# Eight-core macaron block: router first, small results in PSUM, attention scores as block-diagonal split products

### What is the reference?

```python
x = x + 0.5 * moe(layernorm(x)); x = x + attn(layernorm(x)); x = x + 0.5 * moe(layernorm(x))

def moe(x):                      # 32 experts, d_ff 96, top 8 of 32
    p = softmax(x @ gate.T); top, idx = top_k(p, 8); w = top / sum(top)
    prim, sec = idx[:, :4], idx[:, 4:]
    cand = sim[sec[:, :, None], prim[:, None, :]]        # sim with ones on its diagonal
    new_sec = where(max(cand) < 0.5, sec, prim[argmax(cand)])
    combine = sum(one_hot([prim, new_sec]) * w)
    return sum_e(silu(g_e) * u_e @ wd_e.T * combine[:, e])   # g_e, u_e = split(x @ wgu_e.T)

def attn(x):                     # 16 heads of 16, one shared k and v, causal
    scores = q @ k.T / 4; return (softmax(causal(scores)) @ v) @ Wo + bo
```

### Which lines change?

Router 1 moves ahead of the first `GU` on TensorE, ScalarE and VectorE, its small results go partly into the PSUM bank of the down products (free until then), and the copy of the indices to float is gone. `x` is loaded by ScalarE's queue instead of SyncE's. q and k are split: 64 rows a head hold (high, low, high, one) of q against (high, high, low, constant) of k; two heads share one block-diagonal product of 128 rows by 256 columns in fp32r. There is a second transpose of q. Fillers are 6, 1 and 10 early ones, and none from the attention on; before they were 1, 3, 2, 15, 2 and 4. The tanh form of the gate is used for units 0 and 12 only; units 12, 13 and 14 are weighed apart, on GpSimd. All step lists are reordered.

```diff
-ROUTER_STEPS = ("R1a", "R1b", "R1c", "R1d", "R1e", "R1f", "R2b", "R2x", "R2c", "R2d", "R2e", "R2f", "R2g")
+
+SMALL_SIZES = {"iota": E, "total": 2, "total8": 2, "slot8": 2 * TOP, "cand": 2 * SEC * PRIM, "pick": 2 * SEC * PRIM,
+               "best": 2 * SEC, "kept": 2 * SEC, "moved": 2 * SEC, "first": 2 * SEC, "gain": 2 * PRIM, "slot_w": 2 * TOP}
+IN_BANK = ("iota", "total", "pick", "best", "kept", "gain", "slot_w")
+SMALL = sum(SMALL_SIZES.values())
+ROUTER_STEPS = ("R1a", "R1b", "R1d", "R1e", "R1f", "R2b", "R2x", "R2c", "R2d", "R2e", "R2f", "R2g")
...
 PE_STEPS = steps("""
-    XT 0, FL 0, XT 1, FL 1, GU 0 0, RL 0, GU 0 1, GU 1 0, R2a 0, GU 1 1, GU 2 0, R2b 0 0, GU 2 1, R2b 0 1, GU 3 0, FL 2, GU 3
-    1, GU 4 0, FL 3, GU 4 1, GU 5 0, TR 0, GU 5 1, GU 6 0, TR 1, GU 6 1, DN 0, TR 2, DN 1, TR 3, DN 2, TR 4, DN 3, GU 7 0, TR
-    5, DN 4, GU 7 1, TR 6, DN 5, GU 8 0, DN 6, TR 7, GU 8 1, GU 9 0, GU 9 1, TR 8, GU 10 0, GU 10 1, GU 11 0, GU 11 1, TR 9,
-    DN 7, DN 8, TR 10, DN 9, TR 11, DN 10, XT 2, DN 11, QV 0, KT 0, QT 0, FL 4, XT 3, SC 0 0, SC 0 1, KT 1, PT 0 0, SC 0 2, SC
-    1 0, PT 0 1, SC 1 2, SC 0 3, PT 0 2, SC 1 1, SC 1 3, PT 0 3, PV 0 0, PV 0 1, PV 0 2, PT 1 0, PV 0 3, PT 1 1, PV 1 0, PT 1
-    2, PV 1 1, OA 0, PT 1 3, PV 1 2, AT 0, PV 1 3, OA 1, OW 0, XB 0, AT 1, XO 0, OW 1, XO 1, FL 5, RL 1, GU 12 0, GU 12 1, R2a
-    1, GU 13 0, R2b 1 0, GU 13 1, GU 14 0, GU 14 1, GU 15 0, GU 15 1, TR 12, GU 16 0, GU 16 1, TR 13, DN 12, GU 17 0, TR 14,
-    GU 17 1, DN 13, TR 15, DN 14, TR 16, DN 15, TR 17, DN 16, DN 17""")
+    FL 0, XT 0, XT 1, FL 1, RL 0, GU 0 0, GU 0 1, R2a 0, GU 1 0, R2b 0 0, R2b 0 1, GU 1 1, GU 2 0, GU 2 1, GU 3 0, FL 2, GU 3
+    1, GU 4 0, GU 4 1, GU 5 0, TR 0, GU 5 1, GU 6 0, DN 0, TR 1, GU 6 1, TR 2, DN 1, GU 7 0, TR 3, GU 7 1, DN 2, TR 4, DN 3,
+    GU 8 0, TR 5, GU 8 1, GU 9 0, DN 4, TR 6, DN 5, GU 9 1, TR 7, DN 6, GU 10 0, TR 8, DN 7, GU 10 1, DN 8, GU 11 0, TR 9, GU
+    11 1, TR 10, DN 9, XT 2, FL 3, QV 0, TR 11, DN 10, KT 0, DN 11, QT 0, QT 1, FL 4, SC 0 0, SC 0 1, FL 5, XT 3, PT 0 0, SC 0
+    2, KT 1, FL 6, PT 0 1, SC 0 3, PV 0 0, SC 1 0, SC 1 1, SC 1 2, SC 1 3, PT 0 2, PV 0 1, FL 7, PT 0 3, PV 0 2, FL 8, PT 1 0,
+    PV 0 3, PT 1 1, FL 9, PV 1 0, PT 1 2, PV 1 1, PT 1 3, FL 10, PV 1 2, OA 0, PV 1 3, OA 1, AT 0, XB 0, XO 0, AT 1, OW 0, XO
+    1, OW 1, FL 11, RL 1, GU 12 0, GU 12 1, GU 13 0, R2a 1, GU 13 1, R2b 1 0, GU 14 0, GU 14 1, GU 15 0, GU 15 1, GU 16 0, GU
+    16 1, TR 12, GU 17 0, GU 17 1, TR 13, DN 12, TR 14, DN 13, TR 15, DN 14, TR 16, DN 15, TR 17, DN 16, DN 17""")
 ACT_STEPS = steps("""
...
 DVE_STEPS = steps("""
-    LNa 0, LNa 1, LNb 0, LNb 1, XL 0, XL 1, MU 0 0, RL 0, R1a 0, R1b 0, R1c 0, R1d 0, R1f 0, MU 0 1, R1e 0, MU 1 0, MU 1 1,
-    R2b 0 0, R2x 0 0, R2b 0 1, R2x 0 1, MU 2 0, R2c 0, MU 2 1, R2d 0, R2e 0, R2f 0, R2g 0, UC 3 1, UC 3 0, UC 4 0, MU 3 0, MU
-    3 1, MU 4 0, CW 1, CW 0, UC 4 1, MU 4 1, UC 5 0, MU 5 0, TR 0, UC 5 1, MU 5 1, TR 1, UC 6 0, MU 6 0, UC 6 1, MU 6 1, WOC
...
+    LNa 0, LNa 1, LNb 0, LNb 1, XL 0, XL 1, RL 0, R1a 0, R1b 0, R1e 0, R1d 0, R1f 0, MU 0 0, MU 0 1, R2b 0 0, R2b 0 1, R2x 0
+    0, R2x 0 1, MU 1 0, R2c 0, MU 1 1, R2d 0, R2e 0, R2f 0, R2g 0, UC 2 0, UC 2 1, MU 2 0, MU 2 1, UC 3 0, MU 3 0, CW 0, UC 3
+    1, MU 3 1, UC 4 0, MU 4 0, UC 4 1, MU 4 1, UC 5 0, MU 5 0, TR 0, CW 1, UC 5 1, MU 5 1, UC 6 0, MU 6 0, TR 1, UC 6 1, MU 6
...
 POOL_STEPS = steps("""
-    PADS 0, ATC 0, LNp 0, LNp 1, CONST 0, WL 1 0, WL 1 1, WL 2 0, WL 2 1, WL 3 0, WL 2 2, CW 2, WL 3 1, WL 0 2, WL 3 2, WL 1
-    2, WL 4 0, WL 4 1, WL 5 0, WL 5 1, WL 5 2, WL 4 2, WL 0 0, WL 0 1, XB 0, LNp 2, LNp 3, CS 0, CS 1, CM 0, CM 1, LNp 4, CW
-    12, CW 13""")
+    PADS 0, LNp 0, LNp 1, ATC 0, CONST 0, WL 1 0, WL 1 1, WL 2 0, WL 2 1, WL 3 0, WL 0 2, WL 3 1, WL 4 1, WL 4 0, WL 1 2, WL 5
+    0, WL 5 1, WL 2 2, WL 3 2, WL 4 2, WL 5 2, WL 0 0, WL 0 1, XB 0, LNp 2, LNp 3, CS 0, CS 1, CM 0, CM 1, LNp 4, CW 12, CW
+    13, CW 14""")
...
-TANH_UNITS = [0, 1, 9, 10, 11, 12]
+TANH_UNITS = [0, 12]
 PLAIN_GROUPS = [0]
 
-WEIGHED = {"D": [1, 0], "P": [2, 12, 13]}
+WEIGHED = {"D": [0, 1], "P": [12, 13, 14]}
 APART = WEIGHED["D"] + WEIGHED["P"]
-FILLS = [1, 3, 2, 15, 2, 4]
+FILLS = [6, 1, 10, 0, 0, 0, 0, 0, 0, 0, 0, 0]
 LAST_GU = PE_STEPS.index(("GU", FIRST - 1, 1))
+FIRST_TR = PE_STEPS.index(("TR", 0))
 FIRST_DN = PE_STEPS.index(("DN", 0))
-FIRST_OTHER = PE_STEPS.index(("SC", OTHER, 0))
+FIRST_OTHER = min(PE_STEPS.index(("SC", OTHER, c)) for c in range(H // HB))
...
-        q_rows, qs = sb("q_rows", [P, HB, H // HB, QW], f32), sb("qs", [P, H // HB, P], f32)
-        ks = sb("ks", [P, 2, P], f32)
-        k_const_sb = sb("k_const_sb", [P, 1], f32)
+
+        q_rows, qs = sb("q_rows", [P, H, QW], f32r), sb("qs", [P, H // 2, P], f32r)
+        k_hi, ks = sb("k_hi", [P, P], f32r), sb("ks", [P, 2, 2, P], f32r)
+        k_const_sb = sb("k_const_sb", [P, 3], f32)
...
+        def small(r, name):
+            names = list(SMALL_SIZES)
+            first = sum(SMALL_SIZES[k] for k in names[:names.index(name)])
+            return (dn_bank if r == 0 and name in IN_BANK else small_sb)[:, first:first + SMALL_SIZES[name]]
...
-            sp.dma_start(x[:, OWN, :], x_in[OWN]).then_inc(x_loaded[OWN], 16)
-            sp.dma_start(x[:, OTHER, :], x_in[OTHER]).then_inc(x_loaded[OTHER], 16)
...
-                    V.memset(q_rows[:], 1.0).then_inc(pads_ready, 1)
+                    V.memset(ks[:].bitcast(f32), 0.0)
+                    V.memset(q_rows[:].bitcast(f32), 1.0).then_inc(pads_ready, 1)
...
+            act.dma_start(x[:, OWN, :], x_in[OWN]).then_inc(x_loaded[OWN], 16)
+            act.dma_start(x[:, OTHER, :], x_in[OTHER]).then_inc(x_loaded[OTHER], 16)
...
                 elif name == "QV":
                     filled(act, ("QV", 0))
                     act.wait_ge(pads_ready, 1)
-                    copy(q_rows[:, :, :, 0:D].rearrange("p a c d -> p c a d"), job_bank(("QV", 0))[:, 0:C].rearrange("p (c a d) -> p c a d", a=HB, d=D),
-                         scale=D ** -0.5).then_inc(q_copied, 1)
+                    q = job_bank(("QV", 0))[:, 0:C].rearrange("p (h d) -> p h d", h=H)
+                    q4 = q_rows[:].rearrange("p h (s d) -> p h s d", d=D)
+                    copy(q4[:, :, 0, :], q, scale=D ** -0.5)
+                    copy(q4[:, :, 2, :], q, scale=D ** -0.5).then_inc(q_copied, 1)
                 elif name == "QT":
-                    filled(act, ("QT", 0))
-                    copy(qs[:].rearrange("p w n -> p (w n)"), job_bank(("QT", 0))[:]).then_inc(drained_sem(("QT", 0)), 1)
+                    filled(act, step)
+                    copy(qs[:, HB * n:HB * (n + 1), :].rearrange("p w n -> p (w n)"), job_bank(step)[:]).then_inc(drained_sem(step), 1)
                 elif name == "KT":
                     filled(act, step)
-                    if n == OWN:
-                        copy(ks[:, n, :], job_bank(step)[:, 0:P]).then_inc(drained_sem(step), 1)
-                    else:
-                        act.wait_ge(k_const_loaded, 16)
-                        nc.scalar.activation(ks[:, n, :], job_bank(step)[:, 0:P], ACT.Identity, bias=k_const_sb[:, 0:1]).then_inc(ks_ready, 1)
+                    act.wait_ge(k_const_loaded, 16)
+                    if n == OTHER:
+                        drained(act, ("KT", OWN))
+                    nc.scalar.activation(k_hi[:], job_bank(step)[:, 0:P], ACT.Identity, bias=k_const_sb[:, 1 + n:2 + n]).then_inc(k_copied, 1)
...
+            dve.wait_ge(iota_ready, 1)
+            note(V.tensor_copy(small(0, "iota"), iota[:]))
...
-                        link(ins)
-                        if r == 1:
+                        if r == 0:
+                            note(ins)
+                            V.tensor_reduce(neg_top[:, 0:nt], logits[:, 0:nt, 0:E], AX, ALU.max, negate=True).then_inc(top_ready, 1)
+                        else:
+                            link(ins)
                             dve.wait_ge(rstd_ready, LATE + 1)
                             V.tensor_scalar(neg_top[:, 0:nt], logits[:, 0:nt, E], -1.0, rstd[:, 0:1], ALU.mult, ALU.mult).then_inc(top_ready, 1)
-                        else:
-                            V.tensor_scalar(neg_top[:, 0:nt], logits[:, 0:nt, E], -1.0, None, ALU.mult).then_inc(top_ready, 1)
...
-                    elif name == "R1c":
-                        note(V.tensor_copy(top_f[:, 0:nt], top_i[:, 0:nt]))
                     elif name in ("R1d", "R1e"):
                         part = slice(PRIM, TOP) if name == "R1d" else slice(0, PRIM)
-                        if r == 0:
+                        if r == 0 and name == "R1d":
                             dve.wait_ge(ident_ready, 1)
-                        ins = V.tensor_tensor(onehot[:, 0:nt, part], top_f[:, 0:nt, part, None].to_broadcast([P, nt, PRIM, E]),
-                                              iota[:, None, None, :].to_broadcast([P, nt, PRIM, E]), ALU.is_equal)
```

(120 more changed lines are left out.)

19 lines of the change are left out of this document (3 added, 16 removed).

### What does the profiler show before the change?

The page is one execution under the profiler, slowest core; times in us unless marked ns, Lnnn a source line. Parts: engine busy times, 40 slices in busy tenths (PEclk is TensorE's granted clock), DMA queues, the critical chain, the costliest instruction groups (busy, mean ns, idle before and its releaser), DMA issues.

```text
span 164.5 us, 2245 instructions; the slowest of 8 cores (161.6 to 164.5 us)
## 1 busy us (share of the span) xinstructions
PE 146.5 (89%) x758; PEld 119.8 (73%) x758; DVE 86.2 (52%) x210; ACT 66.1 (40%) x135; POOL 58.1 (35%) x71
## 2 busy tenths in 40 slices
PE   0679879499987999999999999959999999799993
PEld 0236256347887988889978878959999778588993
DVE  2226999996693433797743013510221388864631
ACT  2166796365842223322338342433400255244220
POOL 6304997569999999200210000000100100500000
PEclk9999999879999999999998555555555699999999
DMA  3899999970000000000000000000000000000000
GB/s 79 273 339 331 335 311 351 335 221 1 0 0 0 2 4 0 0 0 0 4 0 0 0 2 4 0 0 0 0 4 0 0 0 0 0 0 4 0 2 32
DMA packets 3947, 10.82 MB, mean 66 GB/s; under 512 B 864, under 2 KB 1376, under 8 KB 3936
## 3 DMA queue, kind: packets, MB, share of 16 engines
q1 hardware_dynamic: 3600, 10.64, 20.2%
q10 hardware_dynamic: 336, 0.05, 0.2%
HBM read 10.55 MB, written 0.13 MB: 65 GB/s over the span
## 4 chain that ended last, share of the span: by engine, by line
PE 74%; DVE 14%; DMA 4%; issue 3%; ACT 3%; SPq 0%; DVEq 0%; ACTq 0%
PE gu L683 31%; PE dn L683 18%; PE job L683 12%; PE tr L787 5%; PE job L854 5%; DMA raw<-weights 4%; PE tr L683 2%; DVE h L620 1%; DVE prod L564 1%; ACT w_hi L365 1%; DVE cand L569 1%; DVE woc L639 1%; DVE pick L575 1%; DVE best L576 1%; DVE pick L574 1%
## 5 line engine op out<-in xcount | busy, mean ns | idle before, releaser
L342 POOL TENSOR_TENSOR w_lo<-raw,w_hi 128x512 fp32r<-128x512 f32 x36 | 46.6, 1332 | 5.1 <-ACT w_hi L365 5.1
L683 PE MATMUL gu<-w_hi,xt_hi 128*128 128x512 f32 x64 | 27.2, 425 | 4.6 <-DVE h L620 3.6
L683 PE MATMUL gu<-w_lo,xt_hi 128*128 128x512 f32 x64 | 25.6, 400 | 0.0
L683 PE MATMUL gu<-w_hi,xt_lo 128*128 128x512 f32 x64 | 20.3, 399 | 0.0
L365 ACT ACTIVATE w_hi<-raw 128x1024 fp32r<-128x1024 f32 x18 | 18.5, 1051 | 3.7 <-DMA raw<-weights 3.7
L683 PE MATMUL dn<-w_hi,ht_hi 128*128 128x256 f32 x72 | 19.0, 296 | 0.0
L683 PEld LDWEIGHTS gu<-w_hi,xt_hi 128*128 128x128 f32 x64 | 12.3, 192 | 8.9 <-DVE h L620 4.9
L683 PE MATMUL dn<-w_lo,ht_hi 128*128 128x256 f32 x72 | 17.9, 282 | 0.0
L626 DVE TENSOR_TENSOR ht_lo<-tr,ht_hi 128x512 fp32r<-128x512 f32 x18 | 12.4, 688 | 10.3 <-ACT ht_hi L365 10.2
L365 ACT ACTIVATE ht_hi<-tr 128x512 fp32r<-128x512 f32 x18 | 10.8, 598 | 16.6 <-PE tr L787 14.9
L606 DVE TENSOR_TENSOR gu<-gu,cw 128x256 f32<-128x256 f32 x26 | 10.9, 431 | 11.7 <-ACT h L426 10.6
(11 more groups left out here) (151 smaller groups left out, 231.7 us busy)
## 6 DMA issues: line engine op xcount, KB each, us to landing
raw<-weights SPq DMA_DIRECT2D x18, 512.0 KB, 14.1
wqvk<-qvk_w SPq DMA_DIRECT2D x1, 400.0 KB, 16.0
x<-x_in SPq DMA_DIRECT2D x2, 128.0 KB, 2.3
wo_sb<-wo SPq DMA_DIRECT2D x1, 256.0 KB, 17.4
bo_sb<-bo SPq DMA_DIRECT2D x1, 128.0 KB, 17.2
out_x<-x SPq DMA_DIRECT2D x1, 128.0 KB, 1.7
sim_bd<-sim ACTq DMA_DIRECT2D x4, 4.0 KB, 5.6
gate<-gate_t ACTq DMA_DIRECT2D x1, 32.0 KB, 2.4
```

Source lines behind the costliest of these rows:

```text
L342: ins = V.tensor_tensor(w_lo[:, c, cols], raw[:, c, cols], w_hi[:, c, cols].bitcast(f32), ALU.subtract)
L683: return nc.tensor.matmul(out_, lhs, rhs, start=start, stop=stop, **kw)
```

### How fast was the old version?

| | |
|---|---|
| median of 3 runs | 167.49 us (165.98 to 173.63) |
| profiled execution | 166.26 us, span of its slowest core 164.5 us |
| cores' spans | 161.6 to 164.5 us, granted clock 0.863 to 0.885 |
| busy share | PE 89%, VectorE 52%, ScalarE 40%, GpSimd 35% |
| granted clock, 40 to 86 us | 1.00 |
| granted clock, 86 to 96 / 96 to 122 / 122 to 132 us | 0.66 / 0.50 / 0.59 |
| granted clock, 132 to 164.5 us | 1.00 |
| GpSimd making low halves (two operations a chunk) | 36 x 1,332 ns |
| exponentials of one score tile (ScalarE) | 1.14 us |
| rank product (`pick<-pick,rank`) of router 1 / router 2 | 1.20 / 0.18 us |

### Did it help?

Run time went down by 9.7%.

The changed kernel took 152.74 us (median of 4 runs, 149.94 to 157.23) against 167.09 us (median of 4 runs of the kernel before). The ratio is 0.903, 95% interval 0.890 to 0.916: faster. Its profiled execution took 149.94 us, span of the slowest core 148.2 us, of all cores 144.9 to 148.2 us. Ratios are those of undisturbed executions, without those in which one die ran over 1% longer than the other at a lower granted clock and those over 1.5% above the fastest; stages are compared by medians over the eight cores of a profiled execution.

The account below looks back on a forecast made before the run. TensorE was taken to bound most of the kernel before, busy for 89% of the span. Savings of 9 us at the start, 6 in the attention and 2 in the last layer gave 167.5 - 17 = 150.5 us, range 145 to 158.

Parts of the forecast that it names:

- 9 us at the start: Start, first router: logits before the first gate products, faster small operations and no fillers at 34 us; net 9 us.
- 6 us in the attention: Attention: two 256-column products replace eight passes per score tile, saving some 8 and 1.5 us, minus 3.5 us; net 6 us.
- 2 us at the end: Last layer, behind the second router: two more gate products of 1.4 us fit into TensorE's standing time; net 2 us.
- 3.5 us off for added work and waits: Attention: second transpose of q, split operations and waits for exponentials no longer hidden by short score tiles cost 3.5 us.
- the logits did not come 6 us earlier: Start: logits computed before the first gate products, so the first router's chain should begin about 6 us earlier.
- 23 was predicted: First router: its weights should be ready near 23 us.
- GpSimd's low halves: Start: low halves of the weights, made on GpSimd at 2.6 us a chunk, just in time, costing perhaps 2 us.
- The fillers were to go: Start: TensorE's fillers at 34 us, which took 3.73 us because no gate bank was free, go.
- small results in PSUM: First router: half a dozen slow VectorE operations shrink by 0.8 us each with their results in PSUM.
- 6.6 us of standing: Last layer: TensorE stands from 136.31 to 142.91 us behind the second router.
- The slower outcome that was named: Start and beyond attention: clock without fillers stays half, doubling some 25 us of products, GpSimd voids early gain; 172 us.

### Why the total was right and three of its steps were wrong

The prediction took off 9 us at the start, 6 us in the attention and 2 us at the end, 17 us in all, and came to 150.5 us. The kernel took 152.7 us, 14.4 us less than before by the slowest core and 15.6 us less by the median core. But the parts were 3.1, 12.3 and 0.6 us. The start and the end were put 7.3 us too high and the attention 6.3 us too low: that the sum came close is luck.

**The main cause: the score products fill TensorE's rows, and so the granted clock stays up longer.** Before, a head's scores were a plain fp32 product over 17 rows. The granted clock fell from 1.00 (2.4 GHz) to 0.50 (1.2 GHz) near 90 us. On core 4 TensorE was busy for 5.80 of the 6.00 us from 84 to 90 us and for all of the twelve behind, so idle time does not explain the fall. The attention spent 37.6 of its 45.2 us at the lower clock before, and 20.5 of 32.9 us after. Two kernels that get the scores' values wrong, and serve for their time alone, take the rows apart from the rest. The kernel before with only the rows of its score products raised from 17 to 128, same passes and order, had 17.1 us at the lower clock and an attention of 36.5 us: 8.7 us saved by rows alone. The changed kernel with its score products thinned to 17 rows in plain fp32 had 37.5 us and 44.7 us. Thin and full rows in plain fp32, both in the new order, are 10.7 us apart (44.7 and 34.0 us). That the values take no part was not tested by itself.

The changed kernel's own fall of the clock looks different: it comes behind idle time. These are windows of TensorE on its core 0 (columns: stretch, its length, busy us, granted clock, DMA share, GB/s):

```profile
84.00:85.00 1.00, 0.00 (x0) 1.00 0.00 0
85.00:86.00 1.00, 0.89 (x5) 0.68 0.00 0
86.00:87.00 1.00, 0.95 (x5) 0.50 0.00 0
```

**The step that failed in the attention: the clock was taken as given.** The prediction priced the old tile at 2.07 us and the new one at 0.48 us, both at the half clock (six times the difference is 9.5 us, where it wrote 8), and took 3.5 us off for added work and waits, for which it had no row. So it saw the products' passes as the gain. With the passes put back (plain fp32, 128 rows) the attention took 34.0 us instead of 32.9 us: the passes are worth 1.1 us there, since the heavier products held the clock until 99 to 103 us, where it fell at 84 to 90 us without them. What the new order of steps is worth, with the second transpose and the splitting that came with it, depends on the rows: 0.5 us with thin scores (45.2 and 44.7 us) and 2.5 us with full ones (36.5 and 34.0 us). So 12.3 us are 8.7 for the rows, 2.5 for the order and 1.1 for the passes, or, taken the other way round, 0.5 for the order, 10.7 for the rows and 1.1 for the passes.

The Trainium skill (TensorE: Matmul & The Clock Gate, "What's actually happening") says that the gate acts "based on how busy the PE has been recently". By that reading the kernel before should have kept the upper level, with TensorE busy for 5.80 of 6.00 us from 84 to 90 us and for 6.00 of 6.00 us from 90 to 96 us; the clock of these two stretches is 0.94 and 0.50. The measurement decides: busy time alone did not hold the clock.

**The step that failed at the start: the logits did not come 6 us earlier.** They came 0.8 us earlier. The prediction moved the router ahead of the first gate products but left x where it had been, though the change puts x on ScalarE's queue, where it lands beside the weights: the second half is read at 9.1 us instead of 3.9 us, and the router's first product waits for it. With x on SyncE's queue ahead of the weights again the logits came at 9.0 us, the router ended at 24.2 us (23 was predicted), the first mixture was 7.6 us shorter than before, and the kernel took 148.0 us. So the queue cost 4.5 us of the first mixture, and 4.2 us at the end of the median core. In the traces of these two kernels TensorE never waited for GpSimd's low halves themselves, for which 2 us had been set aside. The fillers were to go; ten of them remained and took 2.3 us at 29 us, and no run leaves them out.

**Right, and too small: small results in PSUM.** Six operations at 0.8 us each were predicted. With all small results in SBUF the router ended 7.6 us later and the kernel took 158.2 us: seven of the operations took 0.9 to 1.3 us instead of 0.2 us, while the reductions among them stayed at 0.2 us. This agrees with the Trainium skill (SBUF — State Buffer, "Who interferes with whom"): "A DVE instruction with two SBUF inputs contends with a GpSimd instruction that reads SBUF", and a reduction doesn't. The single-input comparisons (1.28 us against 0.16 us) fit what it says there of `tensor_scalar`, which can enter a mode that uses both of VectorE's ports. The net gain of the first mixture is about what these two make together: 7.7 us from PSUM, less 4.5 us from the queue, is 3.2 us, and 3.1 us were measured. That leaves nothing for the router's earlier place in a kernel whose x comes late; no run tried that move by itself.

**Wrong at the end: TensorE was not idle.** The prediction read 6.6 us of standing from the chain of waits, which leaves TensorE at 136.31 us and comes back at 142.91 us. The windows of the kernel before show TensorE busy for 5.46 us of that stretch (stretch, its length, then busy us of PE, PEld, DVE, ACT, POOL, clock, DMA share, GB/s):

```profile
136.31:142.91 6.60, 5.46 (x24) 4.15 (x23) 5.92 (x21) 2.45 (x6) 1.36 (x2) 1.00 0.00 0
```

The 24 products there are four gate steps of six; the chain went through VectorE because that is what released the next one. The real idle time was 1.1 us, and 0.6 us were gained.

**The slower outcome that was named did not come.** Without fillers the clock returned at the attention's end as before. With six of the attention's fillers put back the median core ended 0.6 us later, which is within the spread of the executions.

**Not foreseen: GpSimd can hold up a single core.** In the traces of five of the seven kernels made from the changed one, one or two cores of eight ended the first mixture 3.7 to 6 us behind the median, and were the slowest. On each, a VectorE product over 128x512 values, both inputs in SBUF, took 5.6 to 6.1 us, where other cores took 0.7 to 1.9 us, and ended about 0.5 us behind an unbroken row of GpSimd's subtractions. TensorE stood 2.4 to 3.7 us for the result, and its clock fell behind that. It is seen with x on SyncE's queue (146.5 us, the others 140.9 to 144.0 us), so there is more to gain there. The traced execution of the changed kernel has no such core; whether its longer ones (up to 157.23 us) have one is not known.

What stays open: why the time at the lower clock differs between cores of one execution (17 to 27 us), why only some cores are held up by GpSimd, and whether fillers in the attention's idle time gain anything at the full clock.

### What carries over to other kernels?

Where a stretch of TensorE shows the lower granted clock while it is busy, try products that fill all rows before counting passes; a change of only the rows tells in one run whether the clock moves. A load that the first engine waits for belongs ahead of the bulk load in its queue, not beside it in another: here that was worth 4.2 us. Idle time is read from an engine's windows, never from a chain of waits that passes through another engine. Where the slowest core differs from the median one, look at its own trace before a ratio of whole times is explained.

### What did the runs show of the hardware?

- With the same columns and passes, 17-row and 128-row fp32 products differ in what happens to the clock: 37.6 and 17.1 us at 0.50 in the attention of otherwise equal kernels.
- Tiny VectorE operations between SBUF operands took 0.9 to 1.3 us beside GpSimd's 1.33 us subtractions, one with eight values a partition as long as one with 32; the same operation with an operand in PSUM took 0.16 to 0.20 us. Of 128x512 values, such a product took up to 6.05 us, until a row of subtractions had ended.
- A level of 0.81 appeared on most cores of one chip from about 26 us on. The Trainium skill (TensorE: Matmul & The Clock Gate, Part 1) names such a level, 13/16, as a limit on current that takes a whole die. In one untraced execution there, cores 0 and 1 had mean clocks of 0.81, as traced cores at that level have (0.77 to 0.82), while cores 2 and 3 of the same die had 0.93 and 0.95; on this the measurement decides.
